# A gather by index on GpSimd: padded places marked with an index above a bound

**Profiler page.** How to read it: one execution, slowest core, us unless ns; L and a number is a source line. 1 busy time by engine, 2 the same in 40 slices (tenths; PEclk the granted TensorE clock), 3 DMA queues, 4 the chain that set the end, 5 groups by cost and what they waited for, 6 DMA issues and landing times. The chain is left out here.

```text
span 17932.6 us, 314108 instructions
## 1 busy us (share of the span) xinstructions
PE 12364.1 (69%) x64407; PEld 9464.3 (53%) x64408; DVE 11582.9 (65%) x35101; ACT 3617.5 (20%) x9806; POOL 11282.6 (63%) x11462
## 2 busy tenths in 40 slices
PE   4777777777656665755556555551999999866666
PEld 2455555555545554545454444441777777533334
DVE  7877777787756665466666666667555555444445
ACT  0011111111101111122222222220444444100000
POOL 0277777777667776177774777760555555177773
PEclk9855555555577776555555555555999999555555
DMA  6133335000073334222223222232333334122223
GB/s 278 31 101 101 101 101 38 2 2 2 6 82 77 77 77 73 56 55 54 54 54 48 53 54 54 54 48 56 80 80 81 81 81 75 52 52 52 52 52 50
DMA packets 1366855, 1154.82 MB, mean 64 GB/s; under 512 B 565166, under 2 KB 1194101, under 8 KB 1352744
## 3 DMA queue, kind: packets, MB, share of 16 engines
q0 software_dynamic: 366272, 661.64, 16.9%
q1 hardware_dynamic: 918187, 469.85, 10.2%
q10 hardware_dynamic: 82016, 19.87, 1.0%
HBM read 870.94 MB, written 285.88 MB: 65 GB/s over the span
## 5 line engine op out<-in xcount | busy, mean ns | idle before, releaser
L1352 POOL DMA_INDIRECT ml_rows<-s_h2row,ml_idx x1664 | 1582.0, 951 | 1560.9 <-DVE ml_idx L1371 1163.4
L512 POOL DMA_INDIRECT s_rec_src<-pls_rec,pls_slot x1563 | 1583.8, 1013 | 1237.3 <-DVE pls_slot L568 770.5
L976 POOL DMA_INDIRECT ga_rows<-s_hrow,ga_idx x1664 | 1667.6, 1002 | 906.1 <-issue 471.0
L1549 POOL DMA_INDIRECT gc_rows<-s_h3row,gc_idx x1664 | 1576.6, 947 | 896.1 <-issue 445.2
L976 POOL DMA_INDIRECT gb_rows<-s_hrow,gb_idx x1664 | 1681.9, 1011 | 683.3 <-issue 472.0
L790 POOL DMA_INDIRECT mx_rows<-s_xpad,mx_idx x1664 | 1618.4, 973 | 604.5 <-issue 442.7
L512 POOL DMA_INDIRECT s_rec_dst<-pld_rec,pld_slot x1563 | 1568.7, 1004 | 496.4 <-issue 365.6
L1595 PE MATMUL gc_ps<-gc_rows,gc_hot 128*128 128x128 f32 x3328 | 1263.8, 497 | 862.6 <-DMA gc_rows<-s_h3row,gc_idx 448.5
L1595 PEld LDWEIGHTS gc_ps<-gc_rows,gc_hot 128*128 128x128 f32 x3328 | 831.0, 311 | 1295.4 <-DMA gc_rows<-s_h3row,gc_idx 865.5
L622 PE MATMUL pls_ps_at<-pls_table,pls_lo_hot_t 128*128 128x98 f32 x3126 | 1039.4, 449 | 460.1 <-ACT pls_table L530 459.3
L622 PE MATMUL pld_ps_at<-pld_table,pld_lo_hot_t 128*128 128x98 f32 x3126 | 1024.0, 443 | 470.0 <-ACT pld_table L530 468.7
(11 more groups left out here) (434 smaller groups left out, 30062.2 us busy)
## 6 DMA issues: line engine op xcount, KB each, us to landing
s_rec_src<-hist_zeros SPq DMA_DIRECT2D x104, 1056.0 KB, 25.1
ml_attr<-s_rec_src SPq DMA_DIRECT2D x416, 256.0 KB, 2.8
pls_rec<-in_edge_attr_dram SPq DMA_DIRECT2D x390, 256.0 KB
mx_reset<-s_reset_src SPq DMA_DIRECT2D x416, 128.0 KB, 3.0
mx_rows<-s_xpad,mx_idx POOLq DMA_INDIRECT x1664, 2.5
ga_rows<-s_hrow,ga_idx POOLq DMA_INDIRECT x1664, 2.6
gb_rows<-s_hrow,gb_idx POOLq DMA_INDIRECT x1664, 2.6
ml_rows<-s_h2row,ml_idx POOLq DMA_INDIRECT x1664, 2.5
```

The costliest lines, as they stand in the source:

```text
L512: pool.indirect_dma_start(target[:, :], bass.IndirectOffsetOnAxis(ap=slot[g][:, j:j + 1], axis=0), rec[g][:, j, :], None).then_inc(T.moves ...
L976: pool.indirect_dma_start(rows[s][:, j * HEADS:(j + 1) * HEADS, :].rearrange("p h c -> p (h c)"), None, X.hrow[:, :], bass.IndirectOffsetO ...
L1352: pool.indirect_dma_start(rows[g][:, j, :], None, X.h2row[:, :], bass.IndirectOffsetOnAxis(ap=idx[g][:, j:j + 1], axis=0))\
L1549: pool.indirect_dma_start(rows[g][:, j, :], None, X.h3row[:, :], bass.IndirectOffsetOnAxis(ap=idx[g][:, j:j + 1], axis=0))\
```

**Starting point.**

| | us |
|---|---|
| time, median of 3 (17924.58 to 17935.0) | 17927.2 |
| the profiled execution, its own time | 17934.58 |
| its span | 17932.6 |
| GpSimd busy | 11282.6 (63%) |
| VectorE busy | 11582.9 (65%) |
| TensorE matmul busy | 12364.1 (69%) |
| the last layer's gathers on GpSimd, busy | 1576.6 |
| their matmuls, busy | 1263.8 |

**Reference program.**

```python
def _L3_gnn_ref(x, W, b, Wres, bres, edge_val, edge_row, edge_col):
    h = x @ W + b
    msgs = edge_val[:, None] * h[edge_col]
    agg = jax.ops.segment_sum(msgs, edge_row, num_segments=N)
    a = jax.nn.relu(agg)
    out = a + (a @ Wres + bres)
    return out
...
x = _layernorm(x + _L3_gnn_ref(x, L3_gnn_W, L3_gnn_b, L3_gnn_Wres, L3_gnn_bres, edge_weight, src, dst), axis=-1)
```

**Patch.** The indices of padded places, found by a 0 in column 2, get 1,048,576 added, and the gather gets a bound of 12,543, above which a row is skipped without an error. The row buffers are set to zero once, ahead of the first gather. The index is now made by two VectorE instructions with a semaphore between them instead of one.

```diff
+BEYOND = 1 << 20
...
-        idx_ready, hot_ready, summed, added, pool_step, cleared = (
-            S("idx_ready"), S("hot_ready"), S("summed"), S("added"), S("pool_step"), S("cleared"))
+        idx_ready, hot_ready, summed, added, pool_step, cleared, marked = (
+            S("idx_ready"), S("hot_ready"), S("summed"), S("added"), S("pool_step"), S("cleared"), S("marked"))
+        pads = [ctx.enter_context(nc.sbuf_tensor(f"gc_pads{k}", [P, U], F32)) for k in range(4)]
...
             @block.gpsimd
             def _(pool):
+                pool.wait_ge(cleared, 4)
+
                 def unit(i, g):
                     pool.wait_ge(idx_ready, i * 4 + (g + 1))
                     wait_again(pool, summed, i * 4 + (g - 3))
                     pool.sem_inc(pool_step, 1)
                     for j in range(U):
                         pool.indirect_dma_start(rows[g][:, j, :], None, X.h3row[:, :],
-                                                bass.IndirectOffsetOnAxis(ap=idx[g][:, j:j + 1], axis=0))\
+                                                bass.IndirectOffsetOnAxis(ap=idx[g][:, j:j + 1], axis=0),
+                                                bounds_check=NPAD - 1, oob_is_err=False)\
                             .then_inc(T.moves.sems[g][j], 16)
...
             @block.vector
             def _(dve):
+                for g in range(4):
+                    nc.vector.memset(rows[g][:, :, :], 0.0).then_inc(cleared, 1)
                 nc.vector.memset(T.acc[:, :], 0.0).then_inc(cleared, 1)

                 def take_index(i, g):
+                    here = T.m_src[:, bass.ds(i * 4 * U + g * U, U), :]
+                    nc.vector.tensor_scalar(pads[g][:, :], here[:, :, 2], 0.0, float(BEYOND), ALU.is_equal, ALU.mult)\
+                        .then_inc(marked, 1)
+                    dve.wait_ge(marked, i * 4 + (g + 1))
                     T.moves.wait_last(dve, i, g)
-                    nc.vector.tensor_copy(idx[g][:, :], T.m_src[:, bass.ds(i * 4 * U + g * U, U), 0]).then_inc(idx_ready, 1)
+                    nc.vector.tensor_tensor(idx[g][:, :], pads[g][:, :], here[:, :, 0], ALU.add).then_inc(idx_ready, 1)
...
-                dve.wait_ge(cleared, 1)
+                dve.wait_ge(cleared, 5)
```

**Estimate beforehand.** The prediction took the kernel around the change to be bound by GpSimd issuing the gathers. From 17927 us it took 24 us off for the tail and added 3 us for the start: 17906 us, range 17860 to 18010.

**Outcome.** About level: a run takes 0.39% more time than it did.

| | before | after |
|---|---|---|
| time, median | 17932.1 us (6 runs) | 18001.7 us (6 runs) |
| ratio, with its 95% interval | 1 | 1.0039 (1.0026 to 1.0052) |
| span of the profiled execution | 17932.6 us | 17990.0 us |
| the last layer's gathers, GpSimd busy | 1576.6 us | 1658.7 us |
| one of them, mean | 947 ns | 997 ns |

What follows compares the result with a forecast made beforehand.

Steps and rivals of the forecast that it cites:

- GpSimd paces the stage, one gather every 1.25 us.: Last layer's stage: GpSimd's 1664 gather issues, 947 ns each plus short gaps, set the pace at 1.25 us.
- The tail of fully padded chunks loses 24 us, and leaving the fetches out gives them back.: Stage's end, about 50 chunks with all indices row 0: without fetches the tail returns to GpSimd's pitch, minus 24 us.
- The memsets and first marks cost 3 us, the later marks nothing.: Before the first gather: memsets 1.7 us, first three units' marks and semaphores 1.5 us; later marks fit VectorE's idle time.
- The bound's register should be hidden in GpSimd's 0.30 us gap.: Between GpSimd's gather issues: the bound's register was expected to add no time.
- The way to the other side: GpSimd's descriptor routine: 60 ns more on each issue, 100 us, about 18006 us; slower had a chance of 0.31.
- the case of no effect: Whole kernel: a time within 0.2% of before, chance 0.45.
- GpSimd's routine compares each index with the bound and takes longer for it.: GpSimd's descriptor routine in all 1664 issues: comparing every index, 60 ns more each, would cost 100 us; left open.
- If skipped rows shortened the routine, up to 90 us could be won.: GpSimd's descriptor routine: skipped rows' 6% of 947 ns would give up to 90 us more; faster had chance 0.24.

**Why the prediction was wrong: each bounded gather is 50 ns longer.**

The main cause of the measured loss is that an indirect gather that carries a bound takes GpSimd 997 ns instead of 947 ns, and GpSimd's issuing is what paces the stage: 1664 gathers at 50 ns are 83 us. With the bound alone, no index above it and everything else as before, the kernel took 18017 us against 17934 us, and its gathers 999 ns in the mean. The change gives about 22 us of that back in the stage's tail of fully padded chunks, so the stage is 60 us longer and the kernel some 70 us slower, where 21 us less had been forecast. The measured 18001.7 us lies within the stated range of 17860 to 18010 us only because its upper end made room for a longer gather.

Step by step:

- **GpSimd paces the stage, one gather every 1.25 us.** Right. The pitch went to 1.30 us with the longer instruction, and the stage followed.
- **The tail of fully padded chunks loses 24 us, and leaving the fetches out gives them back.** Right, with 22 us measured: the matmuls' delay behind the last gather fell from 20.7 to 2.0 us, and GpSimd waited 3.3 us less. The 24 us were some 3 us too many, since the pitch had been rounded to 1.25 us: in the kernel whose padding comes from different rows the 1663 pitches take 2082.6 us, 1.252 us each. That the reason is the one row named by all indices was only implied by the prediction; it is shown by the kernel that fetches the padding from 128 different rows: with the same bytes its stage is 21 us shorter than before, and its tail has a DMA share of 0.20 where it was 0.84. By its whole time, 17918 us against 17934 us, the gain is not clear of the scatter.
- **The memsets and first marks cost 3 us, the later marks nothing.** Right. From the last instruction of the stage ahead to the first gather it is 21.7 us instead of 19.2 (15553.48 to 15575.13, against 15562.19 to 15581.41), so 2.4 us; the four memsets take 0.485 us each. With all of VectorE's added work but no bound the time was 17938 us, against 17934 us, and the stage itself no longer than before.
- **"The bound's register should be hidden in GpSimd's 0.30 us gap."** This is the step that failed. The gap did stay at 0.30 us, but the cost was never in the gap: it is in the instruction's own busy time. The sum took it for zero, with no row of a bounded gather to rest on, and that zero was multiplied by 1664: it should have been 83 us. The way to the other side that the prediction named, 60 ns a gather and 18006 us, was the right mechanism with nearly the right size; it was given a chance of 0.31, behind the case of no effect.
- **"GpSimd's routine compares each index with the bound and takes longer for it."** Right that it takes longer, mostly wrong in the reason. In a kernel with gathers of four sizes the bound still costs about 43 ns at 32 rows, and about 55 at 128: the larger part is paid once for each instruction. What that part consists of stays open.
- **If skipped rows shortened the routine, up to 90 us could be won.** They don't: a gather whose 128 indices are all skipped takes 1.00 us, like any other that has the bound.

The Trainium skill's page "Perfetto Trace Analysis", in its section "DMA Instruction — SWDGE (GPSIMD)", on DMA instructions whose descriptors GpSimd writes, says that such an instruction ends in the profile when the last descriptor is written, not when the data has moved. The trace agrees: a gather of the tail before shows 0.94 us while rows land up to 20.6 us after their issue. So leaving out bytes need not shorten it. That GpSimd's own work on 128 skipped rows is not shorter either is what the trace after adds, with 1.00 us.

**What to carry to other kernels.**

Where GpSimd's issuing paces a stage, the price of a gather is nearly all that of the instruction, not of its rows: skipping rows by a bound saved none of GpSimd's time, and what lengthens the instruction is paid at every issue. Multiply an unknown by its count before calling it hidden; here 13 ns on each of 1664 gathers would already have used up the 22 us that the tail gives back. And padding should not name one row for all partitions: indices spread over the table took the cost of the tail away without a bound, 21 us of the stage.

**What the runs showed of the hardware.**

- A bound on an indirect gather costs about 50 ns on GpSimd whether it skips none or all of 128 rows (999 ns in the mean with nothing above it, 1.00 us with everything above it, 947 ns without it). At 32 rows it costs about 43 ns, where it cost about 55 at 128 in the same execution.
- A gather of 32 rows takes 877 ns and one of 128 rows 951 ns: about 0.8 ns a row on a base of some 850 ns (an estimate, the straight line through the two).
- Gathers of 128 times the same row of 512 bytes keep the DMA engines busier and move less: share 0.84 to 0.88 at 37 to 38 GB/s before, up to 0.97 at 40 GB/s with the bound alone, against 0.20 at 52 GB/s for 128 different rows. TensorE then gets a chunk only every 1.67 us (30 chunks in 50 us). With 80 rows to a gather in the mean the share is still 0.57 for 0.14, but the gathers keep GpSimd's pitch and nothing is lost.
- Four more instructions of VectorE in a turn of the loop, each with a semaphore wait behind it, are free where the engine waits for a DMA next: with them and no bound its waits for landings shrank from 678 to 590 us, and the stage was not longer (2106.7 us against 2107.2 us).
